# Two layers in one strip pipeline: features and second output one step ahead, the centres' chain in parts, ScalarE's loop written out

## What was changed

- SyncE issues the load of `xc` (rows `later<-x_kept`) right after the second half of the keys, ahead of the store of the similarities and of the load of x three strips on.
- The next strip's first two pieces of keys go ahead of the second network's flips at `p` = 0, on TensorE and ScalarE; the waits on shared banks follow.
- The features of the comparison, before at `p` = 3 (one half before and one behind the tile's attention work), are both made at the end of `p` = 2, in the place of the first two pieces of queries, which move to `p` = 3. ScalarE's squares and VectorE's `compare` move with them; `compare` now stands ahead of `hidden_c` at `p` = 3.
- VectorE's additions of the second network's output (`output_c`) move from `p` = 6 to `p` = 5, and `best_of(n, 0)` from `p` = 5 to `p` = 6.
- `edge` comes in four parts: on TensorE behind the work of `p` = 1, between scores and flips at `p` = 2, and twice behind `p` = 2; its products now all lie in `work[0]`, none in `misc`.
- ScalarE's strips 2 to 49 and 114 to 127 are written out, and its loop from 50 to 113 holds 16 strips, in place of loops of two.

```diff
 (SyncE, strip)
-                if on.b:
-                    store_sims(n)
                 if on.c3:
                     store_out(n, par)
                 if on.ahead:
                     load_keys(n + 1, 1)
+                if on.c1:
+                    load_xc(n, par, on.c3)
+                if on.b:
+                    store_sims(n)
                 if on.x3:
                     load_x(n + 3)
-                if on.c1:
-                    load_xc(n, par, on.c3)
...
 (TensorE, strip)
-                    if p == 3 and on.b:
-                        if ahead:
-                            pe.wait_ge(q_stored.sem, q_stored.at(n + 1, 1))
-                        else:
-                            pe.wait_ge(zct_ready.sem, zct_ready.at(n, 2))
-                        features(n, 0)
+                    if p == 2 and edge_ is not None:
+                        edge(edge_[0], n, edge_[1], edge_[2], on, 1)
...
-                        if on.c3:
-                            for u in range(2):
-                                pe.wait_ge(mixed.sem, mixed.at(n - 1, u + 1))
-                                flip_zc(n, u)
                         if ahead:
                             make_keys(n + 1, 0, on)
                             make_keys(n + 1, 1, on)
+                        if on.c3:
+                            for u in range(2):
+                                if ahead:
+                                    pe.wait_ge(k_stored.sem, k_stored.at(n + 1, u + 1))
+                                else:
+                                    pe.wait_ge(mixed.sem, mixed.at(n - 1, u + 1))
+                                flip_zc(n, u)
...
                         if edge_ is not None:
-                            edge(edge_[0], n, edge_[1], edge_[2], on)
+                            edge(edge_[0], n, edge_[1], edge_[2], on, 0)
                     if p == 2:
                         if b1:
                             project(n - 1, 1)
-                        if ahead:
-                            make_queries(n + 1, 0, on)
-                            make_queries(n + 1, 1, on)
+                        if edge_ is not None:
+                            edge(edge_[0], n, edge_[1], edge_[2], on, 2)
+                            edge(edge_[0], n, edge_[1], edge_[2], on, 3)
+                        if on.b:
+                            for u in range(2):
+                                if ahead:
+                                    pe.wait_ge(v_stored.sem, v_stored.at(n + 1, u + 1))
+                                else:
+                                    pe.wait_ge(zct_ready.sem, zct_ready.at(n, 2 - u))
+                                features(n, u)
                     if p == 3:
-                        if on.b:
-                            if ahead:
-                                pe.wait_ge(q_stored.sem, q_stored.at(n + 1, 2))
-                            else:
-                                pe.wait_ge(zct_ready.sem, zct_ready.at(n, 1))
-                            features(n, 1)
                         if on.c3:
                             pe.wait_ge(exp_ready.sem, exp_ready.at(n, 8))
                             hidden_c(n, 4)
                             hidden_c(n, 5)
+                        if ahead:
+                            make_queries(n + 1, 0, on)
                         if flips_ahead:
                             pe.wait_ge(x1_ready.sem, x1_ready.at(n - 1, 2))
                             flip_features(n + 1, 0, 1 - par)
+                        if ahead:
+                            make_queries(n + 1, 1, on)
...
 (ScalarE)
-            def strips(first, last, on):
-                with act.Fori(0, (last - first) // 2) as s:
-                    for par in range(2):
-                        strip(2 * s + (first + par), on, par)
...
-            strips(2, LAG_B - 2, stage(2))
-            for n in range(LAG_B - 2, LAG_B):
+            for n in range(2, LAG_C + STRIPS):
                 strip(n, stage(n), n % 2)
-            strips(LAG_B, LAG_C, stage(LAG_B))
-            for n in range(LAG_C, LAG_C + 2):
-                strip(n, stage(n), n % 2)
-            strips(LAG_C + 2, N - 2, stage(LAG_C + 2))
-            for n in range(N - 2, N):
+            with act.Fori(3, 7) as r:
+                for k in range(STRIPS):
+                    strip(r * STRIPS + (2 + k), stage(LAG_C + 2), k % 2)
+            for n in range(7 * STRIPS + 2, N):
                 strip(n, stage(n), n % 2)
...
 (VectorE, strip)
+                    if p == 2 and edge_ is not None:
+                        edge(edge_[0], n, edge_[1], edge_[2], 1)
+                    if p == 3 and on.b:
+                        compare(n, 0)
+                        compare(n, 1)
                     if p in (2, 3, 4) and on.c3:
                         hidden_c(n, 2 * p - 4)
                         hidden_c(n, 2 * p - 3)
                     if p == 2:
+                        if edge_ is not None:
+                            edge(edge_[0], n, edge_[1], edge_[2], 2)
                         if on.x2:
                             x_stats(n + 2)
+                        if edge_ is not None:
+                            edge(edge_[0], n, edge_[1], edge_[2], 3)
...
                         if on.b:
-                            compare(n, 0)
-                            compare(n, 1)
                             squares_sum(n, 0)
                             squares_sum(n, 1)
...
-                        if on.b:
-                            best_of(n, 0)
+                        if on.c3:
+                            output_c(n, 0, par)
+                            output_c(n, 1, par)
...
                     if p == 6:
                         if on.b:
+                            best_of(n, 0)
                             best_of(n, 1)
-                        if on.c3:
-                            output_c(n, 0, par)
-                            output_c(n, 1, par)
```

More of the change, by code:

```diff
@@ L700, in make_keys @@
                     pe.wait_ge(normed.sem, normed.at(n, 3))
-                if c < 2 and on is not None:
-                    if on.c3:
-                        pe.wait_ge(zct_ready.sem, zct_ready.at(n - 1, c + 1))
-                    elif on.c2:
-                        pe.wait_ge(mixed.sem, mixed.at(n - 2, c + 1))
+                if c < 2 and on is not None and on.c2:
+                    pe.wait_ge(mixed.sem, mixed.at(n - 2, c + 1))
                 if c == 2:
-                    pe.wait_ge(k_stored.sem, k_stored.at(n, 1))
+                    if on is not None and on.c3:
+                        pe.wait_ge(zct_ready.sem, zct_ready.at(n - 1, 1))
+                    else:
+                        pe.wait_ge(k_stored.sem, k_stored.at(n, 1))
                 pe.sem_inc(gate, 1)
@@ L710, in make_keys, with make_values @@
                    start=True, stop=True).then_inc(k_ready.sem, 1)
-            def make_values(n, u):
+            def make_values(n, u, on=None):
                 first, last_ = V_GROUPS[u]
-                pe.wait_ge(k_stored.sem, k_stored.at(n, 2 + u))
+                if u == 0 and on is not None and on.c3:
+                    pe.wait_ge(zct_ready.sem, zct_ready.at(n - 1, 2))
+                else:
+                    pe.wait_ge(k_stored.sem, k_stored.at(n, 2 + u))
+                pe.sem_inc(gate, 1)
                 for t in range(first, last_):
@@ L721, in make_queries @@
                 p, g = i // NG, i % NG
-                if i < 2:
+                if i < 2 and on is not None and on.b:
+                    pe.wait_ge(fsq_ready.sem, fsq_ready.at(n - 1, i + 1))
+                    pe.wait_ge(dots_ready.sem, dots_ready.at(n - 1, i + 1))
+                elif i < 2:
                     pe.wait_ge(v_stored.sem, v_stored.at(n, i + 1))
-                elif i < 4 and on is not None and on.b:
-                    pe.wait_ge(fsq_ready.sem, fsq_ready.at(n - 1, i - 1))
-                    pe.wait_ge(dots_ready.sem, dots_ready.at(n - 1, i - 1))
                 else:
@@ L889, in strip @@
                         if ahead:
-                            make_keys(n + 1, 2)
-                            make_values(n + 1, 0)
-                            make_values(n + 1, 1)
+                            make_keys(n + 1, 2, on)
+                            make_values(n + 1, 0, on)
+                            make_values(n + 1, 1, on)
                         if b1:
@@ L899, in strip @@
                             project(n - 1, 1)
-                        if ahead:
-                            make_queries(n + 1, 0, on)
-                            make_queries(n + 1, 1, on)
-                    if p == 3:
-                        if on.b:
-                            if ahead:
-                                pe.wait_ge(q_stored.sem, q_stored.at(n + 1, 2))
-                            else:
-                                pe.wait_ge(zct_ready.sem, zct_ready.at(n, 1))
-                            features(n, 1)
```

(142 more changed lines are left out.)

49 lines of the change are left out of this document (removed).

## What the kernel has to compute

```python
x = x + attention(ln_c(x))                      # windows 8x8, keys 12x12, softmax
x = x + ffn0(ln_t(x))                           # relu(q(x) W1 + b1) W2 + b2, 8-bit operands
feat, value = conv(ln_c(x), f_w), conv(ln_c(x), v_w)
centers, value_centers = pool(feat), pool(value)           # 2 x 2 per quadrant and head
sim = sigmoid(beta + alpha * l2norm(ctr) @ l2norm(pts).T)  # points against 4 centres
sim = sim * (arange(M) == argmax(sim))                     # only the best centre
agg = (sim @ value + value_centers) / (sum(sim) + 1.0)
x = x + conv(agg^T @ sim, proj_w)
x = x + ffn1(ln_t(x))
```

## Where the time went without the edit

| | before |
|---|---|
| time, median of 3 | 8059.87 us (8058.34 to 8088.58) |
| profiled execution, its own time | 8113.14 us |
| its span | 8111.4 us |
| PE busy | 6568.8 us (81%) |
| DVE busy | 6155.0 us (76%) |
| ACT busy | 4525.8 us (56%) |
| POOL busy | 2574.6 us (32%) |
| chain that ended last | PE 62%, DVE 17%, issue 11%, ACT 5%, DMA 3% |

### Profiler output for the unedited kernel

How to read it: one execution, slowest core, us unless ns; L and a number is a source line. 1 busy time by engine, 2 the same in 40 slices (tenths; PEclk the granted TensorE clock), 3 DMA queues, 4 the chain that set the end, 5 groups by cost and what they waited for, 6 DMA issues and landing times.

```text
span 8111.4 us, 412332 instructions
## 1 busy us (share of the span) xinstructions
PE 6568.8 (81%) x161908; PEld 5268.6 (65%) x161908; DVE 6155.0 (76%) x20971; ACT 4525.8 (56%) x8986; POOL 2574.6 (32%) x4382
## 2 busy tenths in 40 slices
PE   5888888888888888888888888887888888885555
PEld 4777677767776666666666666666666666764332
DVE  3777777778888788777888778877888778876565
ACT  2555555545666566555556556655566656654545
POOL 2343333333333233332233233332233323331112
PEclk8999999999999899998999899998999999997666
DMA  3333333333333333333333333333333333331211
GB/s 87 84 83 89 81 85 86 86 78 86 97 87 95 81 86 95 84 87 78 92 85 95 79 81 96 86 92 79 88 93 89 89 87 90 95 81 61 65 57 53
DMA packets 915973, 683.25 MB, mean 84 GB/s; under 512 B 691560, under 2 KB 798888, under 8 KB 913950
## 3 DMA queue, kind: packets, MB, share of 16 engines
q1 hardware_dynamic: 914174, 657.66, 32.5%
HBM read 350.43 MB, written 227.25 MB: 71 GB/s over the span
## 4 chain that ended last, share of the span: by engine, by line
PE 62%; DVE 17%; issue 11%; ACT 5%; DMA 3%; SPq 1%; ACTq 0%; DVEq 0%; POOL 0%; POOLq 0%
PE scores_x L754 11%; PE flipped L776 8%; PE bank L734 7%; PE pv L803 4%; PE bank L1054 3%; PE pv L797 3%; DVE maxes L1700 3%; PE bank L737 3%; PE bank L716 3%; PE bank L709 3%; DVE shifted L1708 3%; PE misc L828 2%; DMA later<-x_kept 2%; PE flipped L1097 2%; PE flipped L1018 2%
## 5 line engine op out<-in xcount | busy, mean ns | idle before, releaser
L2087 POOL TENSOR_SCALAR x_new<-x_new,mv_xs,rs_y 120x96 f32<-120x96 f32 x1170 | 811.7, 706 | 3673.2 <-DVE rs_y L1578 3673.2
L754 PE MATMUL scores_x<-keys,queries 64*64 64x144 f32 x24576 | 1101.1, 309 | 633.3 <-DVE shifted L1708 575.3
L754 PEld LDWEIGHTS scores_x<-keys,queries 64*64 64x64 f32 x24576 | 798.8, 141 | 900.3 <-issue 861.7
L1700 DVE TENSOR_REDUCE maxes<-scores_x 128x6 f32<-128x864 f32 x1024 | 1067.3, 1042 | 117.8 <-PE scores_x L754 112.4
L734 PE MATMUL bank<-xt,wq 97*32 97x64 f32 x24576 | 921.1, 227 | 141.7 <-issue 132.4
L737 PE MATMUL bank<-xr,wq 97*32 97x64 f32 x24576 | 920.7, 227 | 65.1 <-issue 64.5
L1708 DVE TENSOR_TENSOR shifted<-scores_x,maxes 128x768 f32<-128x768 f32 x1024 | 970.5, 948 | 0.0
L776 PE MATMUL flipped<-ident,shifted 128*128 128x128 f32 x6144 | 962.8, 297 | 5.5 <-issue 4.5
L1281 ACT ACTIVATE queries<-bank 128x512 f32<-128x512 f32 x768 | 458.6, 597 | 874.5 <-PE bank L737 869.8
L734 PEld LDWEIGHTS bank<-xt,wq 97*32 97x32 f32 x24576 | 785.8, 115 | 205.1 <-issue 183.6
L1293 ACT ACTIVATE probs<-flipped 128x384 f32<-128x384 f32 x1024 | 497.1, 485 | 648.0 <-PE flipped L776 643.3
(11 more groups left out here) (164 smaller groups left out, 13757.8 us busy)
## 6 DMA issues: line engine op xcount, KB each, us to landing
vmain<-v_kept SPq DMA_DIRECT2D x768, 102.0 KB, 2.5
v_kept<-v_new SPq DMA_DIRECT2D x128, 430.3 KB
x_new<-x_dram SPq DMA_DIRECT2D x130, 409.2 KB, 4.0
xn_kept<-xn SPq DMA_DIRECT2D x128, 388.0 KB, 2.9
later<-xn_kept SPq DMA_DIRECT2D x128, 388.0 KB, 3.6
x_tok<-tok_dram SPq DMA_DIRECT2D x128, 384.0 KB, 3.5
x_kept<-x SPq DMA_DIRECT2D x128, 384.0 KB
later<-x_kept SPq DMA_DIRECT2D x128, 384.0 KB, 4.1
```

The costliest lines, as they stand in the source:

```text
L754: last = mm(score[e][64 * j:64 * j + 64, g * NKEY:(g + 1) * NKEY], queries[64 * e:64 * e + 64, par, g, w, :], keys[64 * e:64 * e + 64, g, ...
L1700: V.tensor_reduce(maxes[:, p % 2, :, :], sc, AX.X, ALU.max).then_inc(max_ready.sem, 1)
L2087: last = P.tensor_scalar(x_new[:, t, 0:C], x_new[:, t, 0:C], mv_xs[0:XP, t, 0:1], rs_y[0:XP, AT_X + t:AT_X + t + 1], ALU.subtract, ALU.mult)
```

## A guess before measuring

The prediction took TensorE as the fullest engine while the strips stream, though it also waits. Savings of 240 + 90 + 55 - 130 = 255 us from 8060 us gave 7805 us, range 7660 to 7970 us.

## Timing with the edit

New time over old: 0.9195, so faster.

The kernel after takes 7422.91 us (median; 7414.28 to 7429.18), against 8070.31 us for the kernel before beside it: a ratio of 0.9195, 95% interval 0.9171 to 0.9219, or about 647 us less. The forecast was 7805 us with a range from 7660 to 7970 us: the right direction, and far too little.

A forecast was written before the change was run, and what follows sets the result against it.

The forecast's parts named there:

- the waits around the change pass between engines: While the strips stream, TensorE is the fullest engine but also waits; around the change, waits pass from engine to engine.
- The features, 0.8 us a strip or 90 us: Both feature halves made a step ahead cut TensorE's 4.6 us a strip wait for shifted scores by 0.8 us: 90 us.
- ScalarE's jump and the late load, 240 us together: At strip start, ScalarE's loop jump and VectorE's wait for x_kept go: 2.6 us a strip over 92 strips, 240 us.
- The centres' chain, 55 us: Once in 16 strips VectorE waits 11 us for its first product; splitting over steps gives 8 us, 7 times, 55 us.
- A third taken back for waits that grow, 130 us: TensorE's waits for shifted scores grow and keys ahead of the second network's flips delay those: 130 us lost.
- The way to slower, straight code that stalls for its instructions: ScalarE's straight code of 16 strips stalls 3.4 us every strip: 8220 us; chance of slower 0.06.

## Review

### Why the prediction was right in direction and wrong in size

The kernel became 8.05% faster (7423 us against 8070 us), and the main cause is the earlier features. The features are products of TensorE; ScalarE squares them, and VectorE compares them with the centres. Before, VectorE stood 5.3 us a strip in front of that comparison (3.29 + 2.26 us in the strip read), waiting for the squares, while ScalarE waited for the products. Behind the comparison in VectorE's order stood the maxima of the next tile's scores, and TensorE may write new scores only when VectorE has read the last. So TensorE stood 2.87 us, was busy for 1.17 of 4 us, and ran the next 4 us at 0.57 of its clock. With both halves of the features made a step earlier and nothing else changed, the kernel took 7663 us, 5.3% less. With VectorE then held back at that place by 3.74 us a strip of work that nothing reads, it took 8086 us again.

The forecast was 7805 us, and 7660 us at the lowest. Step by step:

- **That the waits around the change pass between engines, and that the kernel gets faster:** right.
- **The features, 0.8 us a strip or 90 us:** this is the step that failed. They gave about 425 us, 3.9 us for each of 110 strips. The forecast had the right two waits before it, VectorE's 5 us for the squares and TensorE's 4.6 us a strip for scores that VectorE has read, and took a sixth of the second without looking where the first stood. It stood directly in front of the maxima, with no slack: when 411 us of work were put there later, the kernel took 423 us more. VectorE's wait for the squares fell from 649.7 to 272.9 us over the whole kernel, TensorE's for scores from 575.3 to 280.2 us.
- **TensorE's clock was not in the sum.** The same 161908 products took 6568.8 us before and 6320.8 us after; 248 of the 685 us that the profiled span lost is this. The granted clock fell from full (2.4 GHz) to half (1.2 GHz) after TensorE had stood for some 3 us, in strip after strip; from 4000 to 5000 us it is 0.92 on average before, 0.97 with the features early alone and 0.98 after the whole change. The Trainium skill, "TensorE: Matmul & The Clock Gate", Part 1 on the clock gate, says that the array runs at 1.2 GHz once it has been idle and at 2.4 GHz when it has been kept busy; by that rule each such gap costs twice, and the trace agrees.
- **ScalarE's jump and the late load, 240 us together:** too large, and not split. Before, ScalarE's loop held two strips, and ScalarE stood 3.7 us on average at the first instruction behind the jump. Written out alone, ScalarE's order gave 0.77% (about 62 us). The load of `x_kept`, to which VectorE adds the mixing at the start of a strip, put ahead of the others alone gave 1.19% (about 96 us). That is 158 us in sum. Both mechanisms were there: ScalarE's waits at the jump fell from 163.0 to 8.4 us over the whole kernel, and VectorE's for `x_kept` from 199.0 to 16.7 us. But only some two fifths of the first and half of the second were paid. Behind the jump TensorE waited 89 us less for the exponents, and 41 us of that came back as waits for scores.
- **The centres' chain, 55 us:** near enough, but not shown alone. All that the change has beyond the three parts above (the chain once in 16 strips in four parts, keys ahead of flips, the second output a step earlier) is worth 0.57%, about 46 us, give or take half of that. VectorE's wait for the first product of the chain fell from 68.3 to 20.0 us in the kernel, and a 6.0 us wait of TensorE's behind the chain went only with this part. How the three divide the 46 us was not tried, so the near hit may in part be luck.
- **A third taken back for waits that grow, 130 us:** not borne out. The three parts alone add up to 7.27%, and together they gave 7.48%, which is the same within the noise. A wait did grow where the jump alone was taken away; with the three parts together the waits for scores are 259.0 us in the kernel, against 280.2 us with the features alone early. Why the parts simply add up was not tried.
- **The way to slower, straight code that stalls for its instructions:** did not happen. From 4000 to 5000 us in the kernel after, ScalarE's first instruction of a strip waits for VectorE's data alone (18.1 us in 17 times), never for "issue"; before it stood for "issue" nine times there, 33.2 us. With ScalarE's order alone written out, one such wait of 4.1 us is left in 1000 us; its loop of 16 strips still jumps about that often. The Trainium skill, "Runtime: NRT & Kernel Launch", section on instruction fetch mechanics, has the fetch run ahead in straight code and stop at a taken branch whose target is not at hand; the trace agrees with both halves.

The four measured parts, 425, 96, 62 and 46 us, make 629 of the 647 us.

### What to carry to other kernels

When one engine paces another through a short hand-over (here maxima that release the scores), look up what stands directly ahead of that hand-over in its order and waits for a third engine. Here such a wait was paid in full and more (377 us less of it gave 425 us), while VectorE's wait at the start of a strip was paid by half (182 us less gave 96 us) and ScalarE's at its jump by two fifths (155 us less gave 62 us). The wait at the start of a strip stands ahead of a tile's maxima too, so the place alone does not give the share: it says where to try first. Where the hand-over leaves TensorE idle for some 3 us, as here, look for half clock behind it as well; compare TensorE's busy time for the same number of products before and after. Moving only the waiting comparison later helped 2.2% here and moving the products that it needs earlier 5.3%: ScalarE, which stood between the two, was itself waiting for the products (49.3 us in 1000 before, 11.8 us after).

### What the runs showed of the hardware

- A gap of 2.87 us in TensorE's work was followed by 4 us at 0.57 of its clock, and in the strip after it a stretch with 0.81 of 4 us busy by 4 us at 0.50. Over the kernel the same products took 248 us less once most such gaps had gone.
- A jump back in ScalarE's loop of two strips cost ScalarE 3.7 us on average and 4.4 us at most (nine times from 4000 to 5000 us). Taking some 56 of about 60 jumps away, with no other change, brought only 62 us, about 1 us a jump.
